# Straight-line turns on every engine, a new order inside the tile, and centring by a matrix on TensorE

**Profiler page.** One profiled execution on the slowest core, in us unless ns is written; L12 is line 12 of the kernel. 1 busy time (PEld: TensorE's weight loads), 2 busy tenths in 40 slices (PEclk: granted clock), 3 DMA queues, 4 the chain that ended last, 5 costly groups with the idle time before them and its releaser, 6 DMA issues. The chain is left out here.

```text
span 3168.5 us, 149079 instructions
## 1 busy us (share of the span) xinstructions
PE 2987.8 (94%) x61920; PEld 2328.1 (73%) x61920; DVE 2569.2 (81%) x4192; ACT 2011.9 (63%) x3915; POOL 2340.4 (74%) x2485
## 2 busy tenths in 40 slices
PE   8999799999999999999999999999999999999995
PEld 6777577777777776777777777777777777777774
DVE  6666688888888888888888888888888888888883
ACT  4444467666676676666766766666667676676663
POOL 2222498888787887887877878887788887788881
PEclk9999899999999999999999999999999999999997
DMA  3000000000000000000000000000000000000000
GB/s 118 0 0 0 20 8 3 3 3 3 10 30 3 3 3 3 10 29 3 3 3 3 10 30 3 3 3 3 24 16 3 3 3 10 5 3 3 3 3 28
DMA packets 9143, 33.23 MB, mean 10 GB/s; under 512 B 1310, under 2 KB 3100, under 8 KB 7708
## 3 DMA queue, kind: packets, MB, share of 16 engines
q1 hardware_dynamic: 8172, 24.23, 2.2%
q10 hardware_dynamic: 432, 0.26, 0.0%
HBM read 22.39 MB, written 2.10 MB: 8 GB/s over the span
## 5 line engine op out<-in xcount | busy, mean ns | idle before, releaser
L1097 POOL TENSOR_TENSOR rcos<-rcos,rsin 128x512 f32<-128x512 f32 x768 | 967.2, 1283 | 6.2 <-DVE rsin L1167 6.0
L1105 POOL TENSOR_TENSOR rcos<-rcos,rn 128x1024 f32<-128x1024 f32 x384 | 732.2, 1907 | 0.2
L1167 DVE TENSOR_TENSOR rcos<-psum,tab 128x512 f32<-128x512 f32 x768 | 530.8, 691 | 220.0 <-ACT sq L903 110.1
L903 ACT ACTIVATE sq<-psum 128x512 f32<-128x512 f32 x768 | 459.1, 598 | 326.4 <-PE psum L715 305.3
L713 PE MATMUL psum<-wqkv_hi,xs_hi 128*128 128x512 f32 x1152 | 544.0, 472 | 27.9 <-DVE wqkv_lo L232 9.0
L1167 DVE TENSOR_TENSOR rsin<-psum,tab 128x512 f32<-128x512 f32 x768 | 522.9, 681 | 0.0
L725 PE MATMUL psum<-ident_sb,rcos 128*128 128x128 f32 x3072 | 474.5, 277 | 0.8 <-DVE x L1209 0.7
L1174 DVE TENSOR_REDUCE ss<-sq 128x16 f32<-128x1024 f32 x384 | 464.2, 1209 | 0.0
L715 PE MATMUL psum<-wqkv_hi,xs_lo 128*128 128x512 f32 x1152 | 459.7, 399 | 0.0
L714 PE MATMUL psum<-wqkv_lo,xs_hi 128*128 128x512 f32 x1152 | 457.1, 397 | 0.0
L725 PEld LDWEIGHTS psum<-ident_sb,rcos 128*128 128x128 f32 x3072 | 370.5, 141 | 109.4 <-issue 29.7
(11 more groups left out here) (118 smaller groups left out, 5094.3 us busy)
## 6 DMA issues: line engine op xcount, KB each, us to landing
wqkv_sb<-wqkv_dram SPq DMA_DIRECT2D x6, 1536.0 KB, 6.3
wout_sb<-wout_dram SPq DMA_DIRECT2D x6, 512.0 KB, 3.6
out_dram<-xin SPq DMA_DIRECT2D x8, 256.0 KB, 2.0
w_sb<-w_dram SPq DMA_DIRECT2D x6, 341.0 KB, 6.5
xin<-xT_in_dram SPq DMA_DIRECT2D x1, 1792.0 KB, 11.4
w_raw<-wi_dram SPq DMA_DIRECT2D x5, 256.0 KB, 2.7
w_raw<-wo_dram SPq DMA_DIRECT2D x5, 256.0 KB, 3.0
w_sb<-w_dram SPq DMA_DIRECT2D x6, 128.0 KB
```

The costliest lines, as they stand in the source:

```text
L903: nc.scalar.activation(sq[:, c, :], psum[:, b, :], ACT.Square).then_inc(sq_done, 1)
L1097: last = nc.gpsimd.tensor_tensor(c[:, :, own], c[:, :, own], s[:, :, other], ALU.add)
L1105: nc.gpsimd.tensor_tensor(t, t, rn[:, (j - 1) % 2, HEADS * qk:HEADS * (qk + 1)].unsqueeze(2).to_broadcast([P, HEADS, HD]), ALU.mult).then_ ...
L1167: last = nc.vector.tensor_tensor(dst.rearrange("p (h e) -> p h e", e=HD), src, tab[:, t:t + 1, :].to_broadcast([P, 8, HD]), ALU.mult)
```

**Timings so far.**

| what | value |
|---|---|
| median of 3 | 3175.47 us (3173.91 to 3175.68) |
| profiled execution | 3170.64 us, span 3168.5 us |
| PE / PEld busy | 2987.8 us (94%) / 2328.1 us (73%) |
| DVE busy | 2569.2 us (81%) |
| ACT busy | 2011.9 us (63%) |
| POOL busy | 2340.4 us (74%) |
| instructions, all engines | 149079 |
| instruction queue q8 | 528 packets, 8.65 MB |

**Task.**

```python
def attn_layer(x, Wqkv, qs, ksc, Wo):          # 16 heads of 64, window 32 = the whole sequence
    q, k, v = split(x @ Wqkv)
    q = l2norm(q) * qs
    k = l2norm(k) * ksc
    q = q * cos * scale + rotate_half(q) * sin * scale
    k = k * cos / scale + rotate_half(k) * sin / scale
    attn = softmax(where(mask, -max, (q @ k.T) * 8))
    return (attn @ v) @ Wo

def ffn_layer(x, g, bln, W1, b1, W2, b2):      # 341 inner channels
    mu = x.mean(-1, keepdims=True)
    var = ((x - mu) ** 2).mean(-1, keepdims=True)
    xn = (x - mu) / sqrt(var + 1e-05) * g + bln
    a, gate = split(xn @ W1 + b1)
    return a * gelu(gate) @ W2 + b2

for i in range(6):
    x = attn_layer(shift_tokens(x), ...) + x
    x = ffn_layer(shift_tokens(x), ...) + x
```

**Change tried.** The loops over turns are gone: each engine's program is the 50 turns written out, with constants where registers were, and the conditions at layer changes are decided when the program is built. On PE the tile's order is now project 0, 1; transposes 1, 0; both halves of `attend`; transposes 2, 3; project 2, 4, 3, 5; scores; output projection. The first part of the FFN's up projection stands between project 3 and 5. Both PSUM rings and the orders on ACT, POOL and DVE follow. `mean_x` multiplies by identity minus mean, so PSUM holds the centred activation, which ACT copies to `xc`; DVE's subtraction is gone. The exponentials of a tile open ACT's next tile, and DVE's `sum_exp` closes its tile.

```diff
+def last_turn_of_layer(it):
+    return it < TURNS - 1 and it % GROUPS == GROUPS - 1
...
+prepared(nc.vector.tensor_tensor(centre_w[:, :], ident_sb[:, :], mean_w[:, :], ALU.subtract))
...
-                    if c == 5 and runs(it, j, AT_LAG):
+                    if c == 3 and runs(it, j, AT_LAG):
                         pe.wait_ge(oT_high_done, n - AT_LAG + 1)
...
-nc.tensor.matmul(psum[:, X0 + b, :], mean_w[:, :], group_of(it)[:, :, 0:SEQ], start=True,
+nc.tensor.matmul(psum[:, X0 + b, :], centre_w[:, :], group_of(it)[:, :, 0:SEQ], start=True,
                                      stop=True).then_inc(x_full[b], 1)
...
 PE, in a tile:
                             project(it, j, 0)
+                            project(it, j, 1)
                         if runs(it, j, QK_LAG):
+                            transpose_qk(it, j, 1)
                             transpose_qk(it, j, 0)
-                            project(it, j, 1)
                             attend(it, j, 0)
+                            attend(it, j, 1)
-                            transpose_qk(it, j, 1)
-                            attend(it, j, 1)
-                            project(it, j, 2)
+                            transpose_qk(it, j, 2)
                         if j == 0 and has_ffn(it):
                             mean_x(it)
-                            transpose_qk(it, j, 2)
-                            project(it, j, 4)
-                            project(it, j, 5)
                             transpose_qk(it, j, 3)
+                            project(it, j, 2)
+                            project(it, j, 4)
                             project(it, j, 3)
                         if j == 2 and has_ffn(it):
                             ffn_up(it, j, 0)
+                            project(it, j, 5)
+                            score(it, j)
                         if j == 0 and has_ffn(it):
                             mean_square(it)
-                            score(it, j)
...
-                for it in range(START):
+                for it in range(TURNS + 2):
                     turn(it)
-                with nc.Fori(START, TURNS, engines=bass.OrderedEngineSet([pe.engine]), hint_back_edge=True) as it:
-                    turn(it)
-                turn(TURNS)
-                turn(TURNS + 1)
...
 ACT:
+                def centre(it):
+                    key = ("mean", 0, 0)
+                    b = x_ring.bank(key)
+                    act.wait_ge(x_full[b], x_ring.nth(key, it))
+                    nc.scalar.copy(xc[:, :], psum[:, X0 + b, :]).then_inc(x_free[b], 1)
...
 DVE:
-                def centre(it):
-                    for key in (("wo", 2, 0), ("wo", 3, 0)):
-                        dve.wait_ge(x_free[x_ring.bank(key)], x_ring.nth(key, it - 1))
-                    b = x_ring.bank(("mean", 0, 0))
-                    dve.wait_ge(x_full[b], x_ring.nth(("mean", 0, 0), it))
-                    nc.vector.tensor_tensor(samples(xc[:, :]), group_of(it)[:, :, 0:SEQ],
-                                            samples(psum[:, X0 + b, :]), ALU.subtract).then_inc(x_free[b], 1)
```

More of the change, by code:

```diff
@@ L92, in layer_of, with second_turn_of_layer @@
     return layer if isinstance(layer, int) else layer.with_bounds(min_val=0, max_val=LAYERS - 1)
[L95 to L114, removed]
+def second_turn_of_layer(it):
+    return it < TURNS and it % GROUPS == 1
+def last_turn_of_layer(it):
+    return it < TURNS - 1 and it % GROUPS == GROUPS - 1
 class Ring:
@@ L143, in a_ring_keys @@
     for j in range(GT):
-        keys += [("qkv", j, 0), ("qkv", j, 1), ("att", j, 0), ("att", j, 1), ("qkv", j, 2), ("qkv", j, 4), ("qkv", j, 5), ("qkv", j, 3)]
+        keys += [("qkv", j, 0), ("qkv", j, 1), ("att", j, 0), ("att", j, 1), ("qkv", j, 2), ("qkv", j, 4), ("qkv", j, 3)]
         if j == 2:
             keys += [("up", j, c) for c in range(3)]
+        keys += [("qkv", j, 5)]
         if j == 3:
@@ L156, in x_ring_keys @@
     for j in range(GT):
-        keys += [("qkT", j, 0), ("qkT", j, 1)]
+        keys += [("qkT", j, 1), ("qkT", j, 0), ("qkT", j, 2)]
         if j == 0:
             keys += [("mean", j, 0)]
-        keys += [("qkT", j, 2), ("qkT", j, 3)]
+        keys += [("qkT", j, 3)]
         if j == 0:
@@ L186, in build @@
         mean_w = sbuf(root, "mean_w", [P, P])
+        centre_w = sbuf(root, "centre_w", [P, P])
         base = sbuf(root, "base", [P, 4, HD])
@@ L841, in turn @@
                             project(it, j, 0)
+                            project(it, j, 1)
                         if runs(it, j, QK_LAG):
+                            transpose_qk(it, j, 1)
                             transpose_qk(it, j, 0)
-                        if runs(it, j, 0):
-                            project(it, j, 1)
                         if runs(it, j, AT_LAG):
                             attend(it, j, 0)
+                            attend(it, j, 1)
                         if runs(it, j, QK_LAG):
-                            transpose_qk(it, j, 1)
-                        if runs(it, j, AT_LAG):
-                            attend(it, j, 1)
-                        if runs(it, j, 0):
-                            project(it, j, 2)
+                            transpose_qk(it, j, 2)
                         if j == 0 and has_ffn(it):
@@ L856, in turn @@
                         if runs(it, j, QK_LAG):
-                            transpose_qk(it, j, 2)
-                        if runs(it, j, 0):
-                            project(it, j, 4)
-                            project(it, j, 5)
-                        if runs(it, j, QK_LAG):
                             transpose_qk(it, j, 3)
                         if runs(it, j, 0):
+                            project(it, j, 2)
+                            project(it, j, 4)
                             project(it, j, 3)
@@ L866, in turn @@
                             ffn_up(it, j, 0)
+                        if runs(it, j, 0):
+                            project(it, j, 5)
+                        if runs(it, j, QK_LAG):
+                            score(it, j)
                         if j == 0 and has_ffn(it):
                             mean_square(it)
-                        if runs(it, j, QK_LAG):
-                            score(it, j)
                         if j == 3 and has_ffn(it):
@@ L890, in split_w1 @@
                     act.wait_ge(w1_loaded, (layer + 1) * 16)
-                    if not isinstance(it, int):
+                    if it >= GROUPS:
                         key = ("up", 3, 5)
@@ L911, in take_qkT @@
                     m = it * GT + j - QK_LAG
-                    if f == 0:
+                    if f == 1:
                         act.wait_ge(scores_done, known(m))
@@ L972, in exponentials @@
                 def exponentials(it, j):
-                    m = it * GT + j - QK_LAG
+                    m = it * GT + j - P_LAG
                     act.wait_ge(s_done, known(m + 1))
@@ L992, in turn @@
                     for j in range(GT):
+                        if j == 1 and has_ffn(it):
+                            deviation(it)
+                        if j == 2 and has_ffn(it):
+                            normalized_high(it)
+                        if j == 1 and has_ffn(it):
+                            take_parameters(it)
+                        if runs(it, j, P_LAG):
+                            exponentials(it, j)
                         if runs(it, j, 0):
                             square(it, j, 0)
-                            next_shift(it, j)
                         if runs(it, j, 1):
                             norm_logs(it, j)
-                        if j == 2 and has_ffn(it):
-                            normalized_high(it)
+                        if runs(it, j, QK_LAG):
+                            take_qkT(it, j, 1)
                         if runs(it, j, 0):
@@ L1005, in turn @@
                             guess_norms(it, j)
[L1006 to L1009, removed]
                         if runs(it, j, AT_LAG):
                             take_oT(it, j, 1)
+                        if runs(it, j, QK_LAG):
+                            take_qkT(it, j, 2)
+                        if runs(it, j, AT_LAG):
+                            take_oT(it, j, 0)
+                        if j == 0 and has_ffn(it):
+                            centre(it)
+                            square_centred(it)
                         if runs(it, j, 0):
                             square(it, j, 2)
[L1014 to L1019, removed]
+                            next_shift(it, j)
                         if runs(it, j, QK_LAG):
@@ L1023, in turn @@
                             square(it, j, 3)
-                            values(it, j, 4)
-                        if j == 0 and has_ffn(it):
-                            log_variance(it)
                         if j == 1 and has_ffn(it):
@@ L1029, in turn @@
                         if runs(it, j, 0):
```

(70 more changed lines are left out.)

**Outcome.** Change in run time: +2.7%.

The changed kernel takes 3260.22 us (median of 4, 3250.28 to 3266.76) against 3174.69 us before. The ratio is 1.0267, with a 95% interval of 1.0234 to 1.0299: 2.7% slower, where faster was forecast, and outside the predicted range of 3040 to 3165 us.

A forecast was written before the change was run, and what follows sets the result against it. TensorE was taken to set the pace, its matmuls covering 94% of the span. Gains of 52, 30 and 20 us, about 102, less a quarter, gave 3175 - 75 = 3100 us, range 3040 to 3165.

The forecast's parts named there:

- Switching between kinds of matmuls: TensorE's opening projection matmuls: 90 ns surplus each, three switches fewer per tile over 192 tiles, 52 us gained.
- Waits on other engines: Attend's 23.3 us idle for the FFN's addition, the up projection's 21.3 us for copied values: 30 us gained.
- The loop: Output projection's mid-run stops of 0.66 to 0.69 us, 49.2 us in all, read as loop's instruction supply: 20 us gained.
- A quarter given back: Of about 102 us gained, a quarter lost as paired transposes on a two-bank ring wait behind ACT's copies.
- the first two terms: Fewer switches on TensorE, 52 us, and shorter waits on other engines, 30 us: 82 us together.
- The strongest way to the other side: Written-out code stalls TensorE's instruction supply, 0.69 us every tile: 99 us added, about 3192 us; slower had chance 0.14.

**Why the prediction was wrong.**

It said 3100 us, faster with a chance of 0.80; the kernel takes 3260 us. The main cause is TensorE's program written out with constants: the supply of its instructions runs dry at the borders of 256-instruction blocks, and TensorE stands idle 199.7 us with nothing else to wait for (the profile calls it issue) instead of 61.2 us. Of the 144 stops, 141 stand at one place of every 256 instructions of its stream. With the loop over turns put back on TensorE alone, and all else as in the change, the kernel takes 3141 us (0.991 of the kernel before, where the change is at 1.0267). With that loop at two other places of the code it takes 3052 and 3189 us (0.963 and 1.0059), so the written-out form is slower than the loop at each place that was tried. The old order, written out, is slower too: 3299 us, 1.0416.

- **Switching between kinds of matmuls, forecast 52 us less.** Right in kind, and too small as a whole. With the new order and all engines looped, the opening matmul of a projection takes 431 ns instead of 472, which is 0.041 x 1152 = 47 us, and TensorE's busy time falls from 2987.8 to 2920.3 us at nearly the same clock (0.984 and 0.985). In the changed kernel, at the lower mean clock, it takes 450 ns. With the loop moved so that the supply costs what it did before, TensorE is busy 2987.8 - 2906.1 = 82 us less. The surplus over the forecast lies in what it left uncounted: the transposes, now in pairs, cover 429.0 us instead of 474.5, and attention times values, its halves now in a row, 288.6 instead of 332.6; the scores cover 13 us more.
- **Waits on other engines, forecast 30 of 44.6 us.** Right: the up projection's 21.3 us for the copy of values are gone, and those of attend (attention times values) for the FFN's addition went from 23.3 us to 16.6 us, together 28 us.
- **The loop, forecast 20 us gained. This is the step that failed.** The stop of 0.7 us in most turns was read as a cost of the loop. It was one border of a block of 256 instructions that fell in a run of short matmuls, and in the loop it stood at the same place every turn. Written out, the turn is 16 instructions longer than a whole number of blocks, the borders wander through the tile, and idle time by issue grew by 138.5 us instead of falling. The place alone is worth a lot: the same loop moved by 44 instructions takes 3052 us instead of 3141, and by 84 it takes 3189 us.
- **A quarter given back to new waits on ACT's copies.** The transposes wait almost nothing: TensorE's waits for ACT's copies of q and k add up to 7.2 us in the changed kernel (3.1 + 2.0 + 1.3 + 0.8). So little was given back. At equal idle time by issue (64.3 against 61.2 us) and equal clock the new order and the centring take 118 us off, more than the 82 us of the first two terms. The 1.0% that they show in the unmoved loop is less in the main because that loop's borders lie badly: attend's 128 matmuls in a row stop for 69.1 us there, and for 7.4 us with the loop 44 instructions further on.
- **The strongest way to the other side was named rightly and sized too small.** It put a stop of 0.69 us in each of the 192 tiles, for 3192 us. Measured are fewer and longer stops: 144, three quarters of them in attend and the scores at 96.1 / 66 = 1.5 us and 75.1 / 44 = 1.7 us each. To them comes a granted clock of 0.965 instead of 0.985, an estimated 67 us at most, which the prediction has no term for. Its chance of 0.14 was too low: the gain from writing out was inferred from stops that nothing tied to the loop, and "written-out code has to be fetched too" stood in the text without a price.
- **The place of the borders is not the whole of it.** Straight code of the same 45 turns, run once without jumps, takes 3155 us when the turn number stays in a register, 105 us less than with constants. At the same pair of borders the stop is 0.36 us instead of 1.86 us; the packet with the next block starts 3.3 us after the border before it instead of 4.5 us. So it is not the missing jump, nor the length of the straight code, nor code fetched for the first time, but something that goes with the register form. It makes the fetch start earlier at this pair. Why it does, whether by the register instructions themselves or by the different instructions on which the waits then sit, no run here tells; it stays open.

By the traces, a taken jump without a prefetch hint costs 15.1 / 13 = 1.2 us, and 14 such jumps are lost in the noise of the time (0.9839 against 0.9836 with the hint), while full unrolling of all engines costs 3.7% (1.0267 / 0.9897). Against the three places of a loop on TensorE alone it costs from 2.1% (1.0267 / 1.0059) to 6.6% (1.0267 / 0.963). The Trainium skill (Runtime: NRT & Kernel Launch, section Instruction fetch mechanics) says that a taken branch can force a fetch stall, with which the 1.2 us agree, and that this is one reason why kernels prefer full unrolling; for this kernel the measurement decides against it.

**What to carry to other kernels.**

An idle stretch put down to issue inside a run of identical matmuls may be the supply of instructions: count whether such stretches stand at one place of every 256 instructions, as 141 of 144 did here. Before crediting its removal to a rewrite, count how many instructions the run takes per microsecond and ask where the blocks' borders will fall. Change the form of the code (loop or straight) and the order of the work in separate steps: here an order worth up to 3.7% hid under a written-out form that cost more. When small edits far from the hot loop move its time by per cents, try the same code some dozens of instructions further on before reading a cause into the edit.

**What was not expected of the hardware.**

- Moving a loop of TensorE by 44 or 84 instructions, with satisfied waits at the program's start (two of the source's waits make one instruction), changes the kernel from 3141 to 3052 or 3189 us; the granted clock goes with it (0.977, 0.986, 0.975).
- 128 matmuls of 32x32 with their weight loads are 256 instructions, a whole block, and pass in about 1.5 us, so a border falls in or beside every such run; the stop there was between too short to be listed and 5.0 us.
- A program with more instructions was the faster one: 142466 with register waits 3155 us, 140751 with constants 3260 us.
- No block of the changed kernel was entered sooner than 2.17 us after the packet that brought it had started; with the turn number in a register the straight code has the same least time.
